# A fused two-layer transformer block on one Trainium2 core: the first attention takes its query chunks in the order 0, 3, 2, 1

## The chip, the cores and the metric

The kernel runs on one core of one Trainium2 chip, as one launch. The metric is the device time of that launch in microseconds (us). A core has engines that run their own queues and meet only at semaphores: TensorE (PE in the rows, PEld its weight loads), VectorE (DVE), ScalarE (ACT), GpSimd (POOL), and SyncE (SP), which here only issues transfers.

## The reference, cut to what matters

The input x has the shape (2, 2048, 256). The first layer is a "selective" attention with 16 heads of 16 features beside a mixture of experts; a second attention and a low-rank feed-forward follow. The change touches only the first attention, once its penalties FF are known:

```python
att = jnp.einsum('bhid,bhjd->bhij', q, k) / jnp.sqrt(jnp.float32(hd))
att = jnp.where(causal[None, None], att, neg_inf)
S = jax.nn.relu(att[:, 0])
...
FF = jnp.cumsum(S_shifted, axis=1)
att = att - FF[:, None]
...
att = jnp.where(keep[:, None], att, neg_inf)
y = jax.nn.softmax(att, axis=-1) @ v
```

An earlier stage has written FF to HBM twice, causal mask and `keep` folded in as a huge penalty: rows by query (`FFQ`) and turned, rows by key (`FFK`).

## The kernel before, in words

`selective_attention` works in **groups**: 4 heads of one chunk of 512 queries of one batch. There are 2 batches x 4 chunks x 4 head groups = 32 groups, numbered s. Because of the causal mask, chunk q needs the first 4(q+1) blocks of 128 keys: `njs[s]` is 4, 8, 12 or 16. One pair (group, key block J) is a **tile**; there are 320, numbered n. The last four tiles of a group lie on the diagonal and are narrower (512, 384, 256, 128 of the queries).

A tile goes through four engines. PE makes the scores of 4 heads, keys on partitions (`scores`, L1213). DVE subtracts the turned penalties `FFT` from head 0 (`subtract`, L1305). ACT copies heads 1 to 3 out of PSUM (`copy_scores`, L1159), and POOL subtracts `FFT` from these three in one instruction (L1079). ACT then takes the exponential of all 4 heads (L1174), and PE multiplies by the values (`product`, L1226). ACT's order is copy of tile n+1, then exponential of tile n.

The exponential needs each row's maximum, so each group has a second pass ahead of its tiles: PE makes the scores again, queries on partitions, in **units** (`max_chunk`, L1196: one head, 128 queries, up to 512 keys), and DVE subtracts the penalties `FF` and takes the maximum of each unit (L1282 and an accumulator read). A group of chunk q has 16(q+1) units. When all are in, DVE makes the negated maxima in three bf16 parts (`maxima`, L1287 to L1297), PE turns them (`turn_maxima`, L1203), ACT copies them (L1151) and issues a small transfer that appends them as rows to the queries (L1153). Only then can the group's scores begin: `scores` waits for `rows_loaded`.

The order is written out by hand. A table `plan` says which units of coming groups each tile carries: at most `BUDGET` = 5 per tile, while the last tile before a group takes whatever is left of that group. `ended[s]` is the tile that carries group s's last unit, and `turned_at[s]` the tile at whose end PE turns its maxima, never later than the last tile before the group. If that is the very last tile, the next group's scores stand behind the turn on PE (`at_once` is false).

The penalties of one chunk lie in SBUF once as `FF` (for the units) and once as `FFT` (for the tiles). `load_penalties` overwrites `FF` once the last unit of the chunk before is done; the first units of the next chunk are held back by the rule `there`. `load_turned` overwrites `FFT` block by block during the last group of a chunk. SP issues these, the queries and keys (`load_qk`, two groups ahead) and the values (`load_v`) in one queue, each with the waits that stand before it.

Of the kernel before, what the change touches and what calls it, by code (L numbers as in the profile page):

```python
# [985 lines left out]
def selective_attention(nc, c, QS0, KS0, V0, FFQ, FFK, Y0):  # L986
# [3 lines left out]

    NB, T, NH, HD = 2, 2048, 16, 16
# [6 lines left out]
    nq = lambda s: s % 16 // 4  # L998
# [10 lines left out]
    for n, (s, J) in enumerate(tiles):  # L1009
        last = J == njs[s] - 1  # L1010
        while ahead < NS:
# [3 lines left out]
            there = ahead % 4 or n >= ended[ahead - 1] + 2 * (nq(ahead) + 1)  # L1015
# [8 lines left out]
    turned_at = [-1] + [min(ended[s] + 1, first_tile[s] - 1) for s in range(1, NS)]  # L1024

    with ExitStack() as ctx:
# [3 lines left out]
        FF = sb("a0_FF", [P, 4, T])  # L1030
# [20 lines left out]
        ff_loaded = [sem(f"ff_loaded{t}") for t in range(4)]  # L1051
# [19 lines left out]
        def _(pool):  # L1071
            pool.memset(kg[ROWS:P, :, :, :], 1.0).then_inc(ones_set, 1)
            for n, (s, J) in enumerate(tiles):
                c0 = start_of(s, J)
                if s % 4 == 0:
                    pool.wait_ge(fft_loaded[J], fft_count(s, J))
                out = probs[:, n % 3, ND:GH, c0:CHUNK]
                pool.wait_ge(t_copied, n + 1)
                pool.tensor_tensor(out, out, FFT[:, J:J + 1, c0:CHUNK].broadcast_to([P, GH - ND, CHUNK - c0]), ALU.subtract).then_inc(t_added[1], 1)  # L1079

        @block.sync
        def _(sp):
# [36 lines left out]
            load_v(0)  # L1119
            load_v(1)  # L1120
            load_qk(2)
            for n, (s, J) in enumerate(tiles):
# [150 lines left out]
        def _(dve):  # L1273
            def max_chunk(s, k):
# [1093 lines left out]
```

## Time and profile before

| what | value |
|---|---|
| median of 3 runs | 5447.38 us (5447.28 to 5454.23) |
| profiled execution, its own time | 5458.74 us |
| its span in the trace | 5456.9 us |
| this stage in the trace | 2005 to 3534 us, 1529 us |
| first to last exponential of the stage | 1486 us |
| busy in the stage: PE, DVE, POOL, ACT | 1152, 1007, 968, 924 us |

The span is the time between the first and last instruction of one execution. Busy shares are averages over stretches with different limits, so the table only says that no engine fills this stage; POOL is at work 968 us of 1529. The mean granted clock of PE in the stage was 0.79 of its full 2.4 GHz.

### The profile page before, as it was taken

The page shows a single profiled execution, that of the slowest core. Times are in us where ns is not written, and L with a number is a line of the kernel's source. Part 1 is how long each engine was busy: PE and PEld are TensorE (multiplying, and loading weights), DVE is VectorE, ACT ScalarE, POOL GpSimd, SP SyncE. Part 2 cuts the span into 40 slices and gives each one's busy share as a digit, 9 for nine tenths or more (in the row PEclk, how much of TensorE's full clock was granted, in tenths as well). Part 3 has the DMA queues.
Part 4 walks back from the last instruction along what each step waited for, and adds up shares of the span by engine and source line. Part 5 has one row for each costly group of instructions (what it writes and reads, how often), then busy time and mean ns, then how long its engine had stood idle before and what let it go on. Part 6 is the DMA issues. An engine that isn't in the chain of part 4 may idle for free. (4 is left out here: it accounts for less than half of the span.)

```text
span 5456.9 us, 58963 instructions
## 1 busy us (share of the span) xinstructions
PE 3999.3 (73%) x20677; PEld 1783.9 (33%) x20677; DVE 3117.3 (57%) x7374; ACT 2377.0 (44%) x3095; POOL 2368.6 (43%) x1250
## 2 busy tenths in 40 slices
PE   4424867756777827777777778659968999999997
PEld 2202545544454612222222222134213333333333
DVE  4413776945695935677746778333335565555651
ACT  1005352644454413566664666724214444444443
POOL 0021101021101153566764666700117787787786
PEclk9766799976798955788876888879889999999998
DMA  4641212031212142422122331028230110101002
GB/s 163 213 163 46 71 39 105 21 116 47 77 34 92 44 152 73 108 68 75 43 79 67 76 109 39 26 89 286 90 126 13 36 36 26 49 15 34 20 3 101
DMA packets 258976, 418.58 MB, mean 77 GB/s; under 512 B 38112, under 2 KB 190172, under 8 KB 248336
## 3 DMA queue, kind: packets, MB, share of 16 engines
q1 hardware_dynamic: 234976, 297.07, 17.7%
q0 software_dynamic: 22096, 117.60, 5.9%
q8 instruction: 157, 2.57, 0.2%
q14 instruction: 115, 0.94, 0.1%
q10 hardware_dynamic: 1632, 0.39, 0.0%
HBM read 255.85 MB, written 158.55 MB: 76 GB/s over the span
## 5 line engine op out<-in xcount | busy, mean ns | idle before, releaser
L1079 POOL TENSOR_TENSOR a_probs<-a_probs,a_FFT 128x1536 f32<-128x1536 f32 (+1 forms) x320 | 947.3, 2967 | 551.3 <-ACT a_probs L1159 551.1
L1762 POOL TENSOR_TENSOR a_total<-a_total,a_probs 128x1024 f32<-128x1024 f32 x416 | 969.2, 2354 | 109.8 <-ACT a_probs L1807 109.0
L1807 ACT ACTIVATE a_probs<-a_t_ps 128x1024 f32<-128x1024 f32 x512 | 517.2, 1023 | 715.4 <-PE a_t_ps L1863 429.6
L1282 DVE CUSTOM_DVE_ANT_0 a_trash<-a_max_ps,a_FF 128x512 f32<-128x512 f32 (+3 forms) x1280 | 721.4, 606 | 93.6 <-PE a_max_ps L1196 84.5
L1196 PE MATMUL a_max_ps<-a_kg,a_qg 96*128 96x512 bf16 (+3 forms) x1280 | 471.4, 416 | 272.7 <-DVE a_part_max L1282 194.7
L1966 DVE TENSOR_REDUCE a_part_max<-a_max_ps 128x2 f32<-128x1024 f32 x362 | 443.8, 1226 | 314.0 <-PE a_max_ps L1840 312.3
L814 PE MATMUL e_count_ps<-s_FFT,ident_bf 128*128 128x256 bf16 (+1 forms) x2976 | 432.6, 297 | 229.1 <-DVE s_FFT L883 229.1
L1159 ACT ACTIVATE a_probs<-a_t_ps 128x1536 f32<-128x1536 f32 (+1 forms) x320 | 402.0, 1256 | 430.2 <-PE a_t_ps L1213 427.7
L1174 ACT ACTIVATE a_probs<-a_probs 128x2048 f32<-128x2048 f32 (+1 forms) x320 | 527.7, 1649 | 36.8 <-POOL a_probs L1079 36.4
L1858 PE MATMUL a_t_ps<-a_qg,a_kg 64*128 64x512 f32 x2048 | 527.5, 593 | 7.3 <-ACT a_probs L1807 4.6
L1840 PE MATMUL a_max_ps<-a_ks,a_qs 64*128 64x512 bf16 x2898 | 396.7, 380 | 123.8 <-DVE a_part_max L1966 69.8
L616 POOL COPY e_row_now<-e_row_index 128x1 uint32<-128x1 uint32 x26 | 23.2, 891 | 1044.2 <-PE e_y_ps L803 1044.2
L1213 PE MATMUL a_t_ps<-a_qg,a_kg 99*128 99x512 bf16 (+3 forms) x1280 | 412.1, 421 | 69.6 <-DMA a_qg<-a_nmT 53.5
L1305 DVE TENSOR_TENSOR a_probs<-a_t_ps,a_FFT 128x512 f32<-128x512 f32 (+1 forms) x320 | 195.6, 611 | 392.4 <-PE a_t_ps L1213 392.2
L814 PEld LDWEIGHTS e_count_ps<-s_FFT,ident_bf 128*128 128x128 bf16 x2976 | 278.1, 106 | 387.5 <-DVE s_FFT L883 301.6
L1226 PE MATMUL a_pv_ps<-a_probs,a_vg 128*32 128x512 f32 (+3 forms) x2560 | 365.3, 650 | 46.7 <-ACT a_probs L1174 46.4
L718 ACT ACTIVATE s_FFT<-s_upper,s_act_cand 128x512 bf16<-128x512 int16 (+3 forms) x248 | 337.7, 1362 | 8.1
L1196 PEld LDWEIGHTS a_max_ps<-a_kg,a_qg 96*128 96x128 bf16 x1280 | 133.0, 105 | 587.4 <-DVE a_part_max L1282 472.7
L788 PE MATMUL e_h_ps<-e_xsT,e_w 128*128 128x256 f32 x768 | 225.0, 423 | 117.2 <-ACT e_xsT L703 117.2
L883 DVE TENSOR_SCALAR s_FFT<-s_upper,s_cand 128x640 bf16<-128x640 int16 (+2 forms) x558 | 291.7, 553 | 13.0
L1840 PEld LDWEIGHTS a_max_ps<-a_ks,a_qs 64*128 64x128 bf16 x2898 | 119.6, 94 | 501.9 <-DVE a_part_max L1966 240.8
L1213 PEld LDWEIGHTS a_t_ps<-a_qg,a_kg 99*128 99x128 bf16 x1280 | 129.1, 109 | 446.3 <-issue 288.1
(289 smaller groups left out, 5565.0 us busy)
## 6 DMA issues: line engine op xcount, KB each, us to landing
a_FFT<-FFK SPq DMA_DIRECT2D x56, 256.0 KB, 4.9
a_qg<-QS SPq DMA_DIRECT2D x32, 384.0 KB, 8.3
a_kg<-KS SPq DMA_DIRECT2D x8, 1536.0 KB, 9.4
a_vg<-V SPq DMA_DIRECT2D x12, 1024.0 KB, 13.0
a_kg<-KS SPq DMA_DIRECT2D x8, 1152.0 KB, 7.8
XT<-l_ln_xt SPq DMA_DIRECT2D x16, 512.0 KB, 2.6
p_xt<-XT POOLq DMA_DIRECT2D x16, 512.0 KB, 4.1
V<-p_v SPq DMA_DIRECT2D x8, 1024.0 KB, 5.9
```

The source lines that it names most:

```text
L814: m = pe.matmul(count_ps[:, t, 0:w], c.ident_bf[:], marks[t][:, lo:lo + w], start=(lo == 0), stop=(lo + w == n_keys))
L1079: pool.tensor_tensor(out, out, FFT[:, J:J + 1, c0:CHUNK].broadcast_to([P, GH - ND, CHUNK - c0]), ALU.subtract).then_inc(t_added[1], 1)
L1159: act.activation(probs[:, n % 3, ND:GH, c0:CHUNK], t_ps[:, ND:GH, c0:CHUNK], ACT.Copy).then_inc(t_copied, 1)
L1174: act.activation(probs[:, n % 3, :, c0:CHUNK], probs[:, n % 3, :, c0:CHUNK], ACT.Exp).then_inc(exp_done, 1)
L1196: pe.matmul(max_ps[:, i % 2, 0:w], qg[0:ROWS, u, h, t * P:(t + 1) * P], kg[0:ROWS, u, h, ch * CHUNK:ch * CHUNK + w], start=True, stop=True ...
L1213: m = pe.matmul(t_ps[:, h, c0:CHUNK], kg[0:KR, u, h, J * P:(J + 1) * P], qg[0:KR, u, h, c0:CHUNK], start=True, stop=True)
L1282: dve.tensor_tensor_reduce(trash[:, i % 2, 0:w], max_ps[:, i % 2, 0:w], FF[:, t, ch * CHUNK:ch * CHUNK + w], 1.0, -BIG, ALU.subtract, ALU. ...
L1762: pool.tensor_tensor(total[:, s % 2, hs], before, probs[:, n % 3, hs], ALU.add).then_inc(added, 1)
L1807: act.activation(probs[:, n % 3, hs, :], t_ps[:, hs, :], ACT.Exp).then_inc(exp_done, 1)
L1840: m = pe.matmul(unit_ps(s, k, early)[:, odd, :], qs[rows, s % 2, qp, p, queries], ks[rows, kp, p, keys], start=(qp == 0 and kp == 0), stop ...
L1858: pe.matmul(t_ps[:, 2 * p + odd, :], kg[rows, w % 2, p, J * P:(J + 1) * P], qg[rows, s % NQ, p, :], start=True, stop=False)
L1966: dve.tensor_reduce(part_max[:, s % 2, :, p, t, ch], unit, AX.X, ALU.max).then_inc(max_done, 1)
```

## The change

Within a batch the chunks now come in the order 0, 3, 2, 1. `FF` gets a place of its own for chunk 0, so that its penalties and those of the chunk that follows can be in SBUF together; chunks 3, 2 and 1 share the other place. The rule `there` holds units back only ahead of chunks 2 and 1, by 3 and 2 tiles. POOL subtracts head by head: three instructions of one head instead of one of three. Maxima are turned two tiles after a group's last unit instead of one.

```diff
-    nq = lambda s: s % 16 // 4
+    ORDER = (0, 3, 2, 1)
+    nq = lambda s: ORDER[s // 4 % 4]
+    chunk = lambda s: s // 16 * 4 + nq(s)
...
-            there = ahead % 4 or n >= ended[ahead - 1] + 2 * (nq(ahead) + 1)
+            there = ahead % 4 or nq(ahead) in (0, 3) or n >= ended[ahead - 1] + 1 + nq(ahead)
...
-    turned_at = [-1] + [min(ended[s] + 1, first_tile[s] - 1) for s in range(1, NS)]
+    turned_at = [-1] + [min(ended[s] + 2, first_tile[s] - 1) for s in range(1, NS)]
...
-        FF = sb("a0_FF", [P, 4, T])
+        FF = sb("a0_FF", [P, (10 + 58) * P])
...
+        def ff(s, t):
+            q4 = nq(s)
+            at = (0 if q4 else 58 * P) + (4 * q4 * t + t * (t + 1) // 2) * P
+            return FF[:, at:at + (4 * q4 + t + 1) * P]
...
-                out = probs[:, n % 3, ND:GH, c0:CHUNK]
                 pool.wait_ge(t_copied, n + 1)
-                pool.tensor_tensor(out, out, FFT[:, J:J + 1, c0:CHUNK].broadcast_to([P, GH - ND, CHUNK - c0]), ALU.subtract).then_inc(t_added[1], 1)
+                for h in HEADS[1]:
+                    m = pool.tensor_tensor(probs[:, n % 3, h, c0:CHUNK], probs[:, n % 3, h, c0:CHUNK], FFT[:, J, c0:CHUNK], ALU.subtract)
+                m.then_inc(t_added[1], 1)
...
             def load_penalties(s):
-                if s:
-                    sp.wait_ge(max_done, first_unit[s])
+                if s >= 8 and nq(s) == 0:
+                    sp.wait_ge(max_done, first_unit[s - 12])
+                elif s >= 8:
+                    sp.wait_ge(max_done, first_unit[s - 4 if nq(s) == 3 else s])
...
             load_v(0)
+            load_penalties(4)
             load_v(1)
             load_qk(2)
...
-                for r in range(4, NS, 4):
-                    if ended[r - 1] == n - 1:
+                for r in range(8, NS, 4):
+                    if nq(r) and ended[(r - 4 if nq(r) == 3 else r) - 1] == n - 1:
                         load_penalties(r)
+                if s == 8 and J == 0:
+                    load_penalties(16)
...
-                    if J == 0:
-                        for new in range(njs[s], njs[s + 1]):
-                            load_turned(s + 1, new)
+                if s % 4 == 0 and J == 0 and s + 4 < NS and nq(s) == 0:
+                    if s:
+                        sp.wait_ge(t_added[0], n)
+                        sp.wait_ge(t_added[1], n)
+                    for new in range(njs[s], njs[s + 4]):
+                        load_turned(s + 4, new)
```

What the table `plan` gives, in units per tile: before, the tile ahead of the first group of chunks 1, 2 and 3 carries 22, 18 and 9 units, and eight groups of the first batch and seven of the second have their maxima turned in one of the last two tiles ahead of them. After, the tile ahead of chunk 3 carries 39 units, and no tile ahead of chunks 2, 1 or of the second batch's chunk 0 carries more than 5. Five groups of the first batch and four of the second have their maxima turned in one of the last two tiles.

PE in tiles 9 to 11 of the stage (the second to last tiles of group 2; `a_t_ps` are scores, `a_max_ps` units, `a_tr_ps<-ident_bf` the turn of maxima). Before:

```order
L1226 MATMUL a_pv_ps<-a_probs,a_vg 32x512 x4
L1213 MATMUL a_t_ps<-a_qg,a_kg 128x128 x4
L1226 MATMUL a_pv_ps<-a_probs,a_vg 32x384 x4
L1203 MATMUL a_tr_ps<-ident_bf,a_nm_parts 48x128
L1213 MATMUL a_t_ps<-a_qg,a_kg 128x512 x4
L1226 MATMUL a_pv_ps<-a_probs,a_vg 32x256 x4
```

After, at the same place:

```order
L1246 MATMUL a_pv_ps<-a_probs,a_vg 32x512 x4
L1233 MATMUL a_t_ps<-a_qg,a_kg 128x128
L1216 MATMUL a_max_ps<-a_kg,a_qg 128x512 x2
L1233 MATMUL a_t_ps<-a_qg,a_kg 128x128 x3
L1216 MATMUL a_max_ps<-a_kg,a_qg 128x512
L1216 MATMUL a_max_ps<-a_kg,a_qg 128x128
L1216 MATMUL a_max_ps<-a_kg,a_qg 128x512
L1246 MATMUL a_pv_ps<-a_probs,a_vg 32x384 x4
L1216 MATMUL a_max_ps<-a_kg,a_qg 128x512 x2
L1216 MATMUL a_max_ps<-a_kg,a_qg 128x256
L1216 MATMUL a_max_ps<-a_kg,a_qg 128x512 x2
L1246 MATMUL a_pv_ps<-a_probs,a_vg 32x256 x4
```

Ten units of group 4, the first of chunk 3, now stand in tiles 10 and 11, two of them between the scores of head 0 and those of heads 1 to 3.

PE where chunk 2 begins (group 8). Before, the end of the last tile of chunk 1:

```order
L1196 MATMUL a_max_ps<-a_kg,a_qg 128x384
L1196 MATMUL a_max_ps<-a_kg,a_qg 128x512 x3
L1226 MATMUL a_pv_ps<-a_probs,a_vg 32x256 x4
L1203 MATMUL a_tr_ps<-ident_bf,a_nm_parts 48x128
L1213 MATMUL a_t_ps<-a_qg,a_kg 128x512 x5
L1196 MATMUL a_max_ps<-a_kg,a_qg 128x512 x2
```

PE after, where chunk 2 gives way to chunk 1 (group 12), around its first scores:

```order
L1246 MATMUL a_pv_ps<-a_probs,a_vg 32x384 x4
L1223 MATMUL a_tr_ps<-ident_bf,a_nm_parts 48x128
L1233 MATMUL a_t_ps<-a_qg,a_kg 128x512 x4
L1246 MATMUL a_pv_ps<-a_probs,a_vg 32x256 x4
L1233 MATMUL a_t_ps<-a_qg,a_kg 128x512 x4
L1246 MATMUL a_pv_ps<-a_probs,a_vg 32x128 x4
L1233 MATMUL a_t_ps<-a_qg,a_kg 128x512 x4
```

Before, the turn of the group's own maxima stands directly ahead of its scores, behind the long run of units. After, the turn that stands there is that of group 13; group 12's was 14 tiles earlier.

POOL, from its first tile on. Before:

```order
L1079 TENSOR_TENSOR a_probs<-a_probs,a_FFT 128x1536
L1079 TENSOR_TENSOR a_probs<-a_probs,a_FFT 128x3x384
L1079 TENSOR_TENSOR a_probs<-a_probs,a_FFT 128x3x256
L1079 TENSOR_TENSOR a_probs<-a_probs,a_FFT 128x3x128
```

After:

```order
L1089 TENSOR_TENSOR a_probs<-a_probs,a_FFT 128x512 x3
L1089 TENSOR_TENSOR a_probs<-a_probs,a_FFT 128x384 x3
L1089 TENSOR_TENSOR a_probs<-a_probs,a_FFT 128x256 x3
L1089 TENSOR_TENSOR a_probs<-a_probs,a_FFT 128x128 x3
```

Each tile's one instruction has become three of a third of the columns, with one wait ahead of them and one signal behind.

## Rows read from the trace of the kernel before

**Rows 1.** The page's groups; columns: busy us, mean ns of one | idle before, ended by

```profile
L1079 POOL TENSOR_TENSOR a_probs<-a_probs,a_FFT 128x1536 f32<-128x1536 f32 (+1 forms) x320 | 947.3, 2967 | 551.3 <-ACT a_probs L1159 551.1
```

**Rows 2.** Busy by stretch, one for each chunk's four groups, chunks 0 to 3 twice

```profile
2042.00:2144.00 102.00, 70.57 (x281) 20.45 (x282) 51.84 (x194) 37.07 (x40) 33.96 (x17) 0.53 0.28 79
2144.00:2307.00 163.00, 128.09 (x551) 35.99 (x551) 106.14 (x350) 89.37 (x72) 90.35 (x33) 0.72 0.33 86
2307.00:2521.00 214.00, 166.81 (x805) 47.01 (x804) 159.92 (x492) 141.70 (x105) 146.66 (x50) 0.87 0.33 88
2521.00:2799.00 278.00, 215.00 (x1012) 57.93 (x1010) 187.48 (x538) 192.57 (x138) 201.04 (x65) 0.85 0.17 41
2799.00:2891.00 92.00, 64.80 (x276) 19.56 (x276) 49.50 (x175) 37.15 (x39) 35.23 (x16) 0.56 0.35 96
2891.00:3055.00 164.00, 128.93 (x559) 36.31 (x552) 106.71 (x351) 89.98 (x73) 91.19 (x34) 0.72 0.33 86
3055.00:3268.00 213.00, 165.86 (x798) 46.43 (x800) 159.09 (x491) 140.98 (x104) 145.65 (x48) 0.88 0.33 88
3268.00:3529.00 261.00, 197.33 (x970) 52.64 (x970) 163.89 (x461) 189.82 (x133) 197.94 (x64) 0.89 0.13 30
```

Columns of Rows 2: stretch and length in us; busy us (and instructions) of PE, PEld, DVE, ACT, POOL; granted clock of PE; share of the DMA engines; GB/s.

**Rows 3.** Groups of the stage with shapes apart; columns as Rows 1

```profile
L1079 POOL TENSOR_TENSOR a_probs<-a_probs,a_FFT 128x1536 f32<-128x1536 f32 x224 | 773.1, 3457 | 463.3 <-ACT a_probs L1159 463.2
L1282 DVE CUSTOM_DVE_ANT_0 a_trash<-a_max_ps,a_FF 128x512 f32<-128x512 f32 x896 | 585.0, 687 | 67.7 <-PE a_max_ps L1196 59.2
L1174 ACT ACTIVATE a_probs<-a_probs 128x2048 f32<-128x2048 f32 x224 | 426.8, 1906 | 32.9 <-POOL a_probs L1079 32.7
L1159 ACT ACTIVATE a_probs<-a_t_ps 128x1536 f32<-128x1536 f32 x224 | 324.5, 1449 | 337.0 <-PE a_t_ps L1213 336.1 <-ACT a_nmT L1151 0.8
L1305 DVE TENSOR_TENSOR a_probs<-a_t_ps,a_FFT 128x512 f32<-128x512 f32 x224 | 154.8, 691 | 274.0 <-PE a_t_ps L1213 274.0
L1282 DVE DVE_READ_ACCUMULATOR2_ANT a_part_max<- 128x1 f32 x1280 | 106.4, 83 | 0.0
L1282 DVE CUSTOM_DVE_ANT_0 a_trash<-a_max_ps,a_FF 128x128 f32<-128x128 f32 x128 | 36.5, 285 | 9.7 <-PE a_max_ps L1196 9.7
L1079 POOL TENSOR_TENSOR a_probs<-a_probs,a_FFT 128x384 f32<-128x384 f32 x32 | 32.0, 1001 | 50.1 <-ACT a_probs L1159 50.1
```

**Rows 4.** Busy in three shorter stretches; columns as Rows 2

```profile
2184.00:2194.00 10.00, 9.05 (x36) 2.70 (x35) 5.90 (x20) 7.10 (x5) 8.85 (x3) 0.52 0.65 150
2529.00:2567.00 38.00, 30.49 (x152) 8.24 (x151) 31.33 (x99) 29.24 (x18) 29.67 (x9) 1.00 0.18 40
3479.00:3521.00 42.00, 26.75 (x140) 6.28 (x144) 8.16 (x13) 38.23 (x25) 39.93 (x12) 0.92 0.02 4
```

**Rows 5.** ACT's timeline at the start of chunk 1: start us, length us, instruction

```profile
2115.47 0.63 ACT L1174 ACTIVATE a_probs<-a_probs 128x512 f32<-128x512 f32 x1 [0.23 <-POOL a_probs L1079]
2134.14 0.27 ACT L1151 ACTIVATE a_nmT<-a_tr_ps 48x128 bf16<-48x128 f32 x1 [18.05 <-PE a_tr_ps L1203]
...
2143.74 1.91 ACT L1174 ACTIVATE a_probs<-a_probs 128x2048 f32<-128x2048 f32 x1 [0.66 <-POOL a_probs L1079]
```

**Rows 6.** POOL and DVE on the timeline while group 15's maxima are made

```profile
2693.15 6.84 POOL L1079 TENSOR_TENSOR a_probs<-a_probs,a_FFT 128x1536 f32<-128x1536 f32 x2 [0.71 <-ACT a_probs L1159]
2693.16 3.48 DVE L1295 CAST a_nm_parts<-a_nm_rest 128x16 bf16<-128x16 f32 x1
...
2696.67 3.35 DVE L1297 TENSOR_TENSOR a_nm_parts<-a_nm_rest,a_nm_parts 128x16 bf16<-128x16 f32 x1
```

**Rows 7.** DMA issues by size, 2521 to 2600: count, KB each, us to landing

```profile
a_qg<-QS SPq DMA_DIRECT2D x2, 384.0 KB, 10.6
```

**Rows 8.** ACT's timeline from the first tile of group 2 to that of group 3

```profile
2087.84 1.91 ACT L1174 ACTIVATE a_probs<-a_probs 128x2048 f32<-128x2048 f32 x1 [1.24 <-POOL a_probs L1079]
...
2107.04 1.91 ACT L1174 ACTIVATE a_probs<-a_probs 128x2048 f32<-128x2048 f32 x1 [1.24 <-POOL a_probs L1079]
```

**Rows 9.** POOL's timeline late in the last group

```profile
3491.24 13.79 POOL L1079 TENSOR_TENSOR a_probs<-a_probs,a_FFT 128x1536 f32<-128x1536 f32 x4
```

More of the change, by code:

```diff
@@ L1050, in selective_attention @@
         ones_set = sem("ones_set")
-        ff_loaded = [sem(f"ff_loaded{t}") for t in range(4)]
+        ff_loaded = [[sem(f"ff_loaded{odd}{t}") for t in range(4)] for odd in range(2)]
         fft_loaded = [sem(f"fft_loaded{J}") for J in range(16)]
@@ L1062, in selective_attention @@
         block = ctx.enter_context(nc.Block())
+        def ff(s, t):
+            q4 = nq(s)
+            at = (0 if q4 else 58 * P) + (4 * q4 * t + t * (t + 1) // 2) * P
+            return FF[:, at:at + (4 * q4 + t + 1) * P]
         start_of = lambda s, J: max(0, J - 4 * nq(s)) * P
-        fft_count = lambda s, J: (s // 16 * (4 - J // 4) + nq(s) - J // 4 + 1) * 16
+        fft_count = lambda s, J: sum(J < 4 * (nq(4 * r) + 1) for r in range(s // 4 + 1)) * 16
         outputs_before = lambda s, J: s if J >= 1 else s - 1
@@ L1096, in load_penalties @@
             def load_penalties(s):
-                if s:
-                    sp.wait_ge(max_done, first_unit[s])
+                if s >= 8 and nq(s) == 0:
+                    sp.wait_ge(max_done, first_unit[s - 12])
+                elif s >= 8:
+                    sp.wait_ge(max_done, first_unit[s - 4 if nq(s) == 3 else s])
                 for t in range(4):
-                    n_keys = (4 * nq(s) + t + 1) * P
-                    sp.dma_start(FF[:, t, 0:n_keys], FFQ[s // 4, :, t, 0:n_keys]).then_inc(ff_loaded[t], 16)
+                    sp.dma_start(ff(s, t), FFQ[chunk(s), :, t, 0:(4 * nq(s) + t + 1) * P]).then_inc(ff_loaded[s // 4 % 2][t], 16)
             def load_turned(s, J):
                 c0 = start_of(s, J)
-                sp.dma_start(FFT[:, J, c0:CHUNK], FFK[s // 4, :, J, c0:CHUNK]).then_inc(fft_loaded[J], 16)
+                sp.dma_start(FFT[:, J, c0:CHUNK], FFK[chunk(s), :, J, c0:CHUNK]).then_inc(fft_loaded[J], 16)
             def store_y(s):
@@ L1279, in max_chunk @@
                 if s % 4 == 0 and h == 0 and ch == 0:
-                    dve.wait_ge(ff_loaded[t], (s // 4 + 1) * 16)
+                    dve.wait_ge(ff_loaded[s // 4 % 2][t], (s // 8 + 1) * 16)
                 dve.wait_ge(max_ready, i + 1)
-                dve.tensor_tensor_reduce(trash[:, i % 2, 0:w], max_ps[:, i % 2, 0:w], FF[:, t, ch * CHUNK:ch * CHUNK + w],
+                dve.tensor_tensor_reduce(trash[:, i % 2, 0:w], max_ps[:, i % 2, 0:w], ff(s, t)[:, ch * CHUNK:ch * CHUNK + w],
                                          1.0, -BIG, ALU.subtract, ALU.max, accum_out=part_max[:, h * 4 + t, ch:ch + 1]).then_inc(max_done, 1)
```

## The prediction

> **What bounds the kernel now.** I read the page's groups first. POOL's subtraction is busy 947 us and idle 551 us before its instructions, nearly all of it until ACT's copy of the scores arrives [rows 1]. So no engine is full; tiles arrive too late. Next I read busy time by stretch, one for each run of a chunk's four groups [rows 2]. The eight runs last 102, 163, 214, 278 us and then 92, 164, 213, 261 us, 1487 together; the same 16, 32, 48 and 64 tiles have POOL busy 34, 90, 147 and 201 us. Chunk 0 pays 6.4 us for a tile, chunk 3 pays 4.3.
>
> Then the pace inside a run. Where each tile carries 5 units, 9 tiles take 38 us, 4.2 each, with DVE busy 31.3 of 38 [rows 4]. From single durations [rows 3]: a unit of 512 columns costs DVE 0.687 + 0.083 = 0.77 us and one of 128 columns 0.285 + 0.083 = 0.37, so a unit of chunk 3 averages 0.72; five of them and DVE's own subtraction (0.69) make 4.29. Where tiles carry no units, 12 tiles need 39.9 us of POOL in 42 us, 3.46 each, which is POOL's one instruction of 3.457; ACT's copy and exponential make 1.449 + 1.906 = 3.36, just below. So a tile costs the larger of DVE's work and a floor set by POOL: 3.46 for a full one, 2.6, 1.9 and 1.1 for the diagonal ones (ACT's where larger).
>
> Adding that over the 320 tiles with the plan's units gives a **base** of 62, 129, 193, 242 us for the first batch's runs and 60, 129, 193, 242 for the second, 1249 in all. The measured runs hold 40, 34, 21, 36 and 32, 35, 20, 19 us more: 237 us of **rest**. That rest is what the change can move.
>
> The timeline shows its largest part. At the start of chunk 1 the last exponential of chunk 0 begins at 2115.47 and the next at 2143.74, 28.3 us later: the maxima reach ACT only at 2134.14, behind 22 units, and the chain from there (small transfer, scores, copy, POOL) takes 9.6 us [rows 5]. The units are not lost (they are in the base), the chain is. Each group whose maxima are turned in one of the last two tiles ahead of it pays one. The second part is the clock: it is 0.53 to 0.56 of full in the runs of chunk 0 and 0.72 in chunk 1, where such breaks are frequent, against 0.85 to 0.89 in chunks 2 and 3 [rows 2], and a 5-unit stretch in between at 0.52, which is the 1.2 GHz level, has 3 tiles in PE's 9 of 10 busy us [rows 4]; a full tile there took 5.8 us. The third: a cast of 16 columns that begins 0.01 us behind a POOL instruction lasts 3.48 us, and the next small operation 3.35, each as long as one POOL instruction [rows 6]. Others of the same form take 0.17. DVE's subtraction of a coming tile is queued behind them, and that tile came 4 us late.
>
> **The change, term by term.** All of it lies between 2005 and 3534 us of the profiled execution (5458.74 us; its span is 5456.9). The median is 11.4 us below that time; I take the difference off the median.
>
> *Order and plan.* After, only chunk 0's four groups and the one boundary inside chunk 3 have late maxima. Fifteen boundaries were late before, nine are after. Base, same rule, old floor: 82 + 260 + 174 + 106 in the first batch, 1241 in all, 8 less than before. So the order gains nothing in work; it gains in the rest. I size that run by run.
> - Chunk 0, first batch. Its four boundaries stay, three of about 10 us and, ahead of chunk 3, one behind 39 units. Those units are in the base (39 x 0.72 = 28 us; 22 before). To the old 40 us I add 1.5 us for the longer POOL part of four chains, and 2.5 us for keys that come late: load_qk(4) is issued near 2088, and queries and keys of this size land 10.6 us after the issue [rows 7], near 2098, while PE meets their first unit near 2092. PE stalls there 6 us, with the scores of heads 1 to 3 of tile 11 behind it; but the 19.2 us from group 2's to group 3's first exponential [rows 8] hold only 9.1 us of base and a chain on which this tile's units can be spent, so a good half is hidden. Rest 44. Second batch: 38, since its first groups are prepared during chunk 1, but groups 18 and 19 now have their turn in the very last tile.
> - Chunk 3: one boundary (turned two tiles ahead of group 5; groups of that kind show some 7 us), the rest at what groups 9 and 13 show, 2 to 4 us each: 18 and 18, against 36 and 19.
> - Chunk 2: no late boundary, 3.5 us a group for the outputs and the maxima: 14 and 14, against 21 and 20.
> - Chunk 1: 14 and 10, against 34 and 35. This is the largest gain, as every boundary there was late.
>
> The rest is then 44 + 18 + 14 + 14 + 38 + 18 + 14 + 10 = 170 us, 67 less than 237.
>
> *POOL head by head.* A POOL instruction costs 0.18 us plus 2.13 ns a column, from 3.457 us for 1536 and 1.001 for 384 [rows 3]. Three of 512 are 3 x 1.27 = 3.82, 0.37 more than one. Instructions in a row overlap a little: four take 13.79 us [rows 9], 0.04 less than 4 x 3.457. I take +0.27 to +0.3; the bounds are 0 (the 0.18 wholly hidden behind the instruction before) and 0.37. It counts only where POOL sets the pace, on some 84 tiles with under 3 units: with it the base is 83, 262, 178, 111 and 81, 262, 178, 111 us, 1265 instead of 1241, +24 us (0 to +33). In 5-unit tiles POOL has 38 - 29.7 = 8.3 us idle in 9 tiles, 0.9 each [rows 4], which covers it. Without that cover it would cost 0.3 x 236 = 71 us more. The gain is that a cast waits at most 1.27 us instead of 3.45: two waits make 2.5 us where DVE has 3.8 - 0.7 = 3.1 us free in a tile without units. That is in the 2 to 3.5 us a group above.
>
> A rule of the Trainium skill, GPSIMD Engine Reference (2.1 Instruction dispatch), speaks for a smaller price: dispatch costs tens of cycles an instruction. At 30 cycles of 1.2 GHz, an estimate from that page, two more dispatches are 0.05 us and the term +4 us, not +24. The rows have 0.18 us for what does not scale, so I keep theirs.
>
> *Turning one tile later* takes PE's wait for late casts away; it costs where it pushes a turn into the last tile (groups 3, 18, 19), which is counted. *FF's second place* costs no time; 3.8 MB of penalties and 3.1 MB of turned ones now load during chunk 0. In the old run of chunk 0 the DMA engines are busy 0.28 of the time [rows 2], and the tiles there need only small loads; I count 0, at worst 5 us. New penalties for chunks 2 and 1 have 3 and 2 tiles of lead, over 7 us.
>
> **Sum:** 1265 + 170 = 1435 us against 1249 + 237 = 1486. That is 51 to 52 us less, so 5447.4 - 52 = 5395 us.
>
> **The rivals.**
> - *The casts wait as long as before.* Three POOL instructions in a row, with no semaphore between, may hold DVE off for all three. Some 17 groups now have their maxima made just as a stretch without units begins, where POOL has no pause. For it: both operations of [rows 6] waited a whole instruction each. Against it: there the second POOL instruction followed with no gap either, and DVE's got in between. Price: up to 4 us, in about 6 of 10 cases as I count the old ones, 17 x 4 x 0.6 = 40 us. Time 5435. The page of the Trainium skill named above says (same section) that each of the engine's cores starts the next instruction as soon as its own share of the last is done, which would bear this rival out.
> - *Better than said:* the split wholly hidden (-24) and the rest of chunks 1 to 3 nearer to 2 us a group (-12): 5359.
> - *Slower: the clock.* After a break of 43 us ahead of chunk 3 PE could stay at 1.2 GHz, where a full 5-unit tile took 5.8 us instead of 4.2, in the longest dense run there is: 114 such tiles. Past 52 / 1.6 = 33 of them the change loses; at half of them it costs 91 us: 5486. For it: 0.72 after the break ahead of chunk 1. Against it: 0.85 in chunk 3 after a break of 18 us, and 1.00 within it [rows 2, 4].
>
> **How the numbers follow.** Forecast 0.63, casts 0.14, better 0.13, slower clock 0.06, something between 0.04. The forecast's own range is 5370 to 5425 (split 0 to +33, rest 20 either way). For 8 in 10 I reach to the better case and nearly to the casts: 5358 to 5433. What a measurement of this kernel can tell from no change is about 0.2%, 11 us. Faster 0.87, same 0.06 (half of the worse casts), slower 0.07.
>
> **What would show it.** Right: runs near 128, 280, 192, 126 us and 119, 280, 192, 121; POOL 1.27 us an instruction and 3.7 to 3.8 a tile where there are no units; casts never over 1.3 us; a gap of some 43 us ahead of chunk 3 in each batch; PE idle about 6 us for queries of group 4. Wrong: casts of 3.5 us, 5-unit tiles over 4.5 us at full clock, or a clock near 0.5 well into chunk 3.

## The result, and the profile after

| | before | changed |
|---|---|---|
| median, us | 5450.06 (12 executions, 5441.4 to 5454.53) | 5421.22 (12 executions, 5402.52 to 5434.83) |
| profiled execution, us | 5458.74 | 5410.0 |
| granted clock over its span | 0.852 | 0.863 |
| eight chunk runs together, us | 1487.0 | 1441.3 |

The ratio is 0.9947, with the interval [0.9935, 0.9959]: the change saves 29 us. The two profiled executions differ by more, 5458.74 - 5410.0 = 48.7 us, and 45.7 of these lie in the chunk runs.

The changed kernel's busy time by stretch, one for each chunk's four groups, now in the order 0, 3, 2, 1 (columns as in [rows 2]):

```profile
2040.00:2165.00 125.00, 87.53 (x312) 23.97 (x312) 73.35 (x260) 37.34 (x39) 38.35 (x47) 0.53 0.26 63
2165.00:2448.00 283.00, 225.26 (x1083) 62.04 (x1076) 222.54 (x666) 194.57 (x138) 220.06 (x194) 0.90 0.25 62
2448.00:2647.00 199.00, 152.92 (x755) 43.28 (x756) 137.02 (x396) 141.71 (x104) 158.71 (x144) 0.86 0.26 65
2647.00:2772.00 125.00, 93.27 (x503) 28.01 (x501) 83.56 (x252) 89.00 (x72) 100.09 (x98) 0.86 0.32 91
2772.00:2889.00 117.00, 82.78 (x309) 23.34 (x310) 71.13 (x239) 37.63 (x40) 39.77 (x49) 0.58 0.37 96
2889.00:3169.00 280.00, 223.42 (x1080) 61.68 (x1076) 220.88 (x666) 194.24 (x137) 219.51 (x193) 0.90 0.24 62
3169.00:3364.00 195.00, 146.93 (x758) 42.54 (x756) 137.03 (x396) 142.32 (x105) 159.55 (x145) 0.89 0.26 65
3364.00:3481.00 117.00, 86.10 (x446) 23.86 (x446) 62.38 (x175) 85.81 (x68) 95.63 (x93) 0.83 0.15 36
```

Against [rows 2], chunk 1 fell from 163 to 125 and from 164 to 117 us, and its clock rose from 0.72 to 0.86 and 0.83. Chunk 2 fell from 214 to 199 and from 213 to 195. Chunk 0 pays for it, 125 and 117 us instead of 102 and 92, and chunk 3 takes 283 and 280 instead of 278 and 261. To a tenth of a microsecond, from first to first exponential:

| chunk run | 0 | 3 | 2 | 1 | 0 | 3 | 2 | 1 |
|---|---|---|---|---|---|---|---|---|
| foretold | 128 | 280 | 192 | 126 | 119 | 280 | 192 | 121 |
| measured | 125.3 | 282.4 | 199.8 | 124.5 | 117.2 | 280.0 | 194.9 | 117.4 |

The group of POOL's subtractions on the changed kernel's page, which answers to [rows 1], and below it the same line in this stage with the full shape alone, which answers to the first row of [rows 3]:

```profile
L1089 POOL TENSOR_TENSOR a_probs<-a_probs,a_FFT 128x512 f32<-128x512 f32 (+2 forms) x960 | 1036.8, 1112 | 421.1 <-ACT a_probs L1179 419.5
```

```profile
L1089 POOL TENSOR_TENSOR a_probs<-a_probs,a_FFT 128x512 f32<-128x512 f32 x672 | 836.5, 1275 | 361.6 <-ACT a_probs L1179 360.6
```

An instruction of 512 columns takes 1.275 us, as worked out from two old shapes. POOL is busy 90 us more and idle 130 us less.

Ahead of chunk 3 stands the long gap. ACT's timeline there:

```profile
2126.44 0.63 ACT L1194 ACTIVATE a_probs<-a_probs 128x512 f32<-128x512 f32 x1 [0.51 <-POOL a_probs L1089]
2155.32 0.27 ACT L1171 ACTIVATE a_nmT<-a_tr_ps 48x128 bf16<-48x128 f32 x1 [28.25 <-PE a_tr_ps L1223]
...
2165.26 1.91 ACT L1194 ACTIVATE a_probs<-a_probs 128x2048 f32<-128x2048 f32 x1 [0.95 <-POOL a_probs L1089]
```

That is 38.8 us from one exponential to the next (foretold: some 43). The late queries of group 4 are there too, in PE's timeline:

```profile
2093.11 0.29 PE L1233 MATMUL a_t_ps<-a_qg,a_kg 99*128 99x128 bf16 x1
2098.08 1.04 PE L1216 MATMUL a_max_ps<-a_kg,a_qg 96*128 96x512 bf16 x2 [4.69 <-DMA a_qg<-QS]
```

PE idles 4.7 us behind the scores of head 0, where the prediction put 6.

What went other than foretold are the four small DVE operations that make the three bf16 parts. DVE and POOL on the changed kernel's timeline while group 10's maxima are made, at the start of group 9:

```profile
2496.44 0.20 DVE L1307 TENSOR_REDUCE a_neg_max<-a_part_max 128x16 f32<-128x48 f32 x1
...
2496.49 7.40 POOL L1089 TENSOR_TENSOR a_probs<-a_probs,a_FFT 128x512 f32<-128x512 f32 x6 [3.88 <-ACT a_probs L1179]
2496.68 1.12 DVE L1311 CAST a_nm_parts<-a_neg_max 128x16 bf16<-128x16 f32 x1
...
2497.83 1.19 DVE L1313 TENSOR_TENSOR a_nm_rest<-a_neg_max,a_nm_parts 128x16 f32<-128x16 f32 x1
...
2499.06 1.18 DVE L1315 CAST a_nm_parts<-a_nm_rest 128x16 bf16<-128x16 f32 x1
2500.28 1.20 DVE L1317 TENSOR_TENSOR a_nm_parts<-a_nm_rest,a_nm_parts 128x16 bf16<-128x16 f32 x1
...
2501.40 0.68 DVE L1325 TENSOR_TENSOR a_probs<-a_t_ps,a_FFT 128x512 f32<-128x512 f32 x1
2502.13 1.46 PE L1233 MATMUL a_t_ps<-a_qg,a_kg 99*128 99x512 bf16 x3 [4.48 <-DVE a_probs L1325]
```

POOL has six instructions in a row. No operation waits longer than one of them, but all four wait: 1.12 + 1.19 + 1.18 + 1.20 = 4.7 us. In [rows 6] two waited 6.8 us. The last row shows what this does: DVE's own subtraction is queued behind them, PE needs the score bank it frees, and PE stands still 4.5 us. It no longer waits at the turn of the maxima, but it waits.

A wait of PE is not yet time lost. ACT's exponentials around this place are the last of group 8 and the third of group 9:

```profile
2496.31 0.62 ACT L1194 ACTIVATE a_probs<-a_probs 128x512 f32<-128x512 f32 x1
...
2509.76 1.90 ACT L1194 ACTIVATE a_probs<-a_probs 128x2048 f32<-128x2048 f32 x1
```

The same two, and one row of PE between them, in a kernel of the experiments below that makes only one bf16 part, where this wait of PE is gone:

```profile
2484.57 0.62 ACT L1194 ACTIVATE a_probs<-a_probs 128x512 f32<-128x512 f32 x1
...
2491.01 0.94 PE L1258 MATMUL a_tr_ps<-ident,a_oT 128*128 128x128 f32 x4 [3.10 <-ACT a_oT L1183]
...
2498.00 1.90 ACT L1194 ACTIVATE a_probs<-a_probs 128x2048 f32<-128x2048 f32 x1
```

The first is 13.45 us long and the second 13.43: without the late subtraction PE waits 3.10 us for ACT's copy of the outputs instead. The small operations do cost time where the tiles carry 5 units. In chunk 3 the two tiles behind group 6's maxima take 8.4 and 5.8 us here and 5.0 and 4.2 with one part (from exponential to exponential).

The same four over the stage, in the changed kernel:

```profile
L1311 DVE CAST a_nm_parts<-a_neg_max 128x16 bf16<-128x16 f32 x32 | 28.2, 880 | 1.1
L1313 DVE TENSOR_TENSOR a_nm_rest<-a_neg_max,a_nm_parts 128x16 f32<-128x16 f32 x32 | 26.7, 834 | 1.1
L1315 DVE CAST a_nm_parts<-a_nm_rest 128x16 bf16<-128x16 f32 x32 | 26.0, 812 | 1.1
L1317 DVE TENSOR_TENSOR a_nm_parts<-a_nm_rest,a_nm_parts 128x16 bf16<-128x16 f32 x32 | 21.7, 679 | 1.1
```

and in the kernel before:

```profile
L1291 DVE CAST a_nm_parts<-a_neg_max 128x16 bf16<-128x16 f32 x32 | 33.4, 1045 | 1.1
L1293 DVE TENSOR_TENSOR a_nm_rest<-a_neg_max,a_nm_parts 128x16 f32<-128x16 f32 x32 | 12.0, 374 | 1.1
L1295 DVE CAST a_nm_parts<-a_nm_rest 128x16 bf16<-128x16 f32 x32 | 15.3, 479 | 1.1
L1297 DVE TENSOR_TENSOR a_nm_parts<-a_nm_rest,a_nm_parts 128x16 bf16<-128x16 f32 x32 | 16.7, 521 | 1.1
```

Undisturbed, each takes 0.17 us, 22 us for all 128. They cost DVE 77 us before and 103 after, although the split was to free them.

### The profile page after: what moved, and what is told of

It reads as the page before. It is cut to its first block and busy times, and to the rows that moved or that the text cites. A ratio compares the mean times of both kernels' runs of the same rounds, so it can differ in the third digit from the quotient of the medians.

```text
span 5408.3 us, 59612 instructions
## 1 busy us (share of the span) xinstructions
PE 3953.0 (73%) x20677; PEld 1772.6 (33%) x20677; DVE 3139.6 (58%) x7374; ACT 2380.5 (44%) x3095; POOL 2458.4 (45%) x1890
## 5 line engine op out<-in xcount | busy, mean ns | idle before, releaser
L1089 POOL TENSOR_TENSOR a_probs<-a_probs,a_FFT 128x512 f32<-128x512 f32 (+2 forms) x960 | 1036.8, 1112 | 421.1 <-ACT a_probs L1179 419.5
L1216 PE MATMUL a_max_ps<-a_kg,a_qg 96*128 96x512 bf16 (+3 forms) x1280 | 455.9, 403 | 279.0 <-DVE a_part_max L1302 185.9
L1233 PE MATMUL a_t_ps<-a_qg,a_kg 99*128 99x512 bf16 (+3 forms) x1280 | 393.7, 401 | 72.1 <-DMA a_qg<-a_nmT 31.3
L788 PE MATMUL e_h_ps<-e_xsT,e_w 128*128 128x256 f32 x768 | 222.6, 419 | 117.2 <-ACT e_xsT L703 117.2
L1894 PE MATMUL a_pv_ps<-a_probs,a_vg 128*32 128x512 f32 x2048 | 272.7, 605 | 2.3 <-ACT a_probs L1827 2.3
```

The costliest lines, as they stand in the source:

```text
L1089: m = pool.tensor_tensor(probs[:, n % 3, h, c0:CHUNK], probs[:, n % 3, h, c0:CHUNK], FFT[:, J, c0:CHUNK], ALU.subtract)
L1216: pe.matmul(max_ps[:, i % 2, 0:w], qg[0:ROWS, u, h, t * P:(t + 1) * P], kg[0:ROWS, u, h, ch * CHUNK:ch * CHUNK + w], start=True, stop=True ...
L1233: m = pe.matmul(t_ps[:, h, c0:CHUNK], kg[0:KR, u, h, J * P:(J + 1) * P], qg[0:KR, u, h, c0:CHUNK], start=True, stop=True)
```

## The experiments

Each ratio is to the kernel before, timed beside the other. "Runs" is the sum of the eight chunk runs in the one profiled execution of each kernel; that of the kernel before was 9 us above its median and that of the changed kernel 11 below, so differences of some 10 us between two rows of this column show nothing. The last two columns are rows of the waits over the whole stage: PE's wait at the turn of the maxima, and its wait for DVE's subtraction. About 7 us of the first is at the very start, in every kernel.

| kernel | ratio [interval] | runs, us | four small ops on DVE, us | PE waits at the turn | PE waits for DVE's subtraction |
|---|---|---|---|---|---|
| before | 1 | 1487.0 | 77.4 | 34.0 | 1.5 |
| split alone | 0.9985 [0.9973, 0.9997] | 1481.0 | 74.5 | 22.5 | 1.2 |
| turn alone | 1.0051 [1.0033, 1.0068] | 1510.3 | 92.5 | 13.3 | 31.6 |
| order alone | 0.9968 [0.9955, 0.9981] | 1457.8 | 123.3 | 45.5 | 1.9 |
| order + turn | 0.9954 [0.9937, 0.9971] | 1453.8 | 123.0 | 9.1 | 43.3 |
| order + split | 0.9948 [0.9931, 0.9966] | 1454.9 | 96.8 | 24.7 | 1.3 |
| changed (all three) | 0.9947 [0.9935, 0.9959] | 1441.3 | 102.6 | 9.2 | 19.0 |
| changed, one bf16 part | 0.9910 [0.9895, 0.9926] | 1422.6 | 27.5 | 7.3 | 3.2 |
| before, one bf16 part | 0.9927 [0.9908, 0.9947] | 1442.8 | 35.3 | 9.9 | 0.7 |

### One edit at a time, and two at a time

Order alone is the changed kernel with these two edits undone; the next kernels undo one of them, or make one of them alone in the kernel before:

```diff
-    turned_at = [-1] + [min(ended[s] + 2, first_tile[s] - 1) for s in range(1, NS)]
+    turned_at = [-1] + [min(ended[s] + 1, first_tile[s] - 1) for s in range(1, NS)]
...
-                for h in HEADS[1]:
-                    m = pool.tensor_tensor(probs[:, n % 3, h, c0:CHUNK], probs[:, n % 3, h, c0:CHUNK], FFT[:, J, c0:CHUNK], ALU.subtract)
-                m.then_inc(t_added[1], 1)
+                out = probs[:, n % 3, ND:GH, c0:CHUNK]
+                pool.tensor_tensor(out, out, FFT[:, J:J + 1, c0:CHUNK].broadcast_to([P, GH - ND, CHUNK - c0]), ALU.subtract).then_inc(t_added[1], 1)
```

**Order alone.**

> The new chunk order and FF's second place alone; POOL one instruction a tile, maxima turned one tile after the last unit. Theory (the order removes late boundaries, the split costs 24 us and buys shorter port waits): no split cost, but casts wait up to 3.45 us each in some 17 groups; 30 to 45 us below before, ratio 0.992 to 0.9945, runs of chunks 1 and 2 shorter as in the changed kernel, casts of 3.4 us in them. Rival (the split and the later turn carry the gain): within 10 us of before, ratio 0.998 to 1.002.

Measured 0.9968, 17 us below before, so between what the theory and the rival said. The order brings the larger part of the 29 us, but not all that I had put on it. It also raises the small operations from 77 to 123 us: more groups make their maxima where tiles carry no units and POOL has no pause.

**Split alone.**

> The kernel before with POOL head by head alone. Theory: 82 tiles with few units at a floor of 3.8 instead of 3.46 cost up to 24 us, and shorter casts give back some 10 to 20; 0 to 15 us slower, ratio 1.000 to 1.003. Rival (the split carries the gain through the casts): 15 to 30 us faster, ratio 0.9945 to 0.997.

Measured 0.9985, 8 us faster, outside both: even in the old order the split gains a little more than it costs.

**Turn alone.**

> The kernel before with maxima turned two tiles after the last unit instead of one, nothing else. Theory: PE no longer stands before late casts (up to 4 us in some six groups), but groups 3, 10 to 12 us each where the turn is pushed into the last tile (3, 9, 18, 19, 25) pay 0 to 4 us more; within 10 us of before, ratio 0.998 to 1.002. Rival (the later turn carries the gain): 15 us or more faster, ratio under 0.997.

Measured 1.0051, 28 us slower, outside both. First, the wait does not go away. PE of the kernel before at group 11's maxima, made during group 10:

```profile
2439.45 0.30 PE L1203 MATMUL a_tr_ps<-ident_bf,a_nm_parts 128*48 128x128 bf16 x1 [4.52 <-DVE a_nm_parts L1297]
```

DVE and PE of the kernel with the turn alone, same place in the program:

```profile
2444.36 3.36 DVE L1293 TENSOR_TENSOR a_nm_rest<-a_neg_max,a_nm_parts 128x16 f32<-128x16 f32 x1
2447.76 0.17 DVE L1295 CAST a_nm_parts<-a_nm_rest 128x16 bf16<-128x16 f32 x1
2447.97 0.18 DVE L1297 TENSOR_TENSOR a_nm_parts<-a_nm_rest,a_nm_parts 128x16 bf16<-128x16 f32 x1
2448.06 0.68 DVE L1305 TENSOR_TENSOR a_probs<-a_t_ps,a_FFT 128x512 f32<-128x512 f32 x1
...
2448.80 1.46 PE L1213 MATMUL a_t_ps<-a_qg,a_kg 99*128 99x512 bf16 x3 [5.12 <-DVE a_probs L1305]
```

PE passes the turn, issues the next score, and waits 5.12 us for the subtraction that stands behind the same small operations. Over the stage the two waits make 34.0 + 1.5 = 35.5 us before and 13.3 + 31.6 = 44.9 with the turn moved. But at this place nothing is lost by it: the slowest tile there takes 7.7 us, from exponential to exponential, in both kernels.

The 28 us lie elsewhere; the same steps of ACT show where the eight runs became 23 us longer. The turns of groups 6, 13, 22 and 29 now fall into one of the last two tiles ahead of them, and the starts of these groups take 9 us more. Groups 6, 9 and 10 and their fellows of the second batch, 22, 25 and 26, take another 22 us more, and some 8 are won in other places. In groups 6 and 22 the small operations of the next group now meet POOL's subtraction (0.77, 0.18, 3.32 and 2.54 us, where each took under 0.2 before); what holds up groups 9, 10, 25 and 26 was not taken apart.

**Order and turn, no split.**

> The changed kernel with POOL's one instruction a tile back. Theory: floor 3.46 instead of 3.8 on 84 tiles, 24 us less, against casts that again wait 3.4 us and delay DVE's next subtraction; the two nearly cancel, within 12 us of the changed kernel, ratio to before 0.992 to 0.996. Rival (the split is what makes the new order pay): 25 us or more slower than the changed kernel, ratio 0.999 or more.

Measured 0.9954 against 0.9947: the same within the intervals, as the theory had it. The waits of this kernel (engine, tile and line, what it waits for; us in total, times, longest):

```profile
PE a_t_ps L1232 <- DVE a_probs L1324: 43.3, 15, 6.8
PE a_tr_ps L1222 <- DVE a_nm_parts L1316: 9.1, 3, 7.4
```

and of the changed kernel, with the split:

```profile
PE a_t_ps L1233 <- DVE a_probs L1325: 19.0, 9, 4.5
PE a_tr_ps L1223 <- DVE a_nm_parts L1317: 9.2, 3, 7.5
```

The split takes 24 of these 52 us of waiting away. The runs are 12.5 us shorter with it, the medians 4, which is under the spread; that POOL's longer tiles take the rest back fits this, but was not measured apart.

**Order and split, no turn.**

> The changed kernel with maxima turned one tile after the last unit again; order and split stay. The sixth corner of the three parts. Theory (the later turn pays only where a group's maxima are made in tiles without units, and there it saves up to 4 us while casts are late; with POOL split the casts are late by less): 0 to 8 us slower than the changed kernel, ratio to before 0.9945 to 0.9965, the two runs of chunk 2 between 200 and 206 us. Rival (the turn is worth as much with the split as without it): 10 us or more slower than the changed kernel, ratio 0.997 or more, runs of chunk 2 at 209.

Measured 0.9948, as with the turn; that and chunk 2 at 204.3 and 206.3 us are the theory's case. The two waits make 24.7 + 1.3 = 26.0 us without the later turn and 28.2 with it. In the profile it shortens the runs by 13.6 us, in the medians by nothing. The steps of ACT show a gain and a price: with the later turn groups 9, 10, 25 and 26 together are 18 us shorter, and the starts of groups 3, 5, 18, 19 and 21, whose turn is pushed into one of the last two tiles, take 12.5 us more (without the split 17 shorter and 15 more).

### What the small operations are worth

**One bf16 part instead of three.** The second and third part of the maxima stay zero, so the softmax subtracts a coarser maximum; three of four small operations of each group are left out.

```diff
-                dve.tensor_copy(nm_parts[:, 0], neg_max[:]).then_inc(nm_steps, 1)
-                dve.wait_ge(nm_steps, s * 4 + 2)
-                dve.tensor_tensor(nm_rest[:], neg_max[:], nm_parts[:, 0], ALU.subtract).then_inc(nm_steps, 1)
-                dve.wait_ge(nm_steps, s * 4 + 3)
-                dve.tensor_copy(nm_parts[:, 1], nm_rest[:]).then_inc(nm_steps, 1)
-                dve.wait_ge(nm_steps, s * 4 + 4)
-                dve.tensor_tensor(nm_parts[:, 2], nm_rest[:], nm_parts[:, 1], ALU.subtract).then_inc(nm_ready, 1)
+                dve.tensor_copy(nm_parts[:, 0], neg_max[:]).then_inc(nm_ready, 1)
...
+            dve.memset(nm_parts[:, 1:3], 0.0).then_inc(nm_steps, 1)
```

> The changed kernel with the negated maxima in one bf16 part instead of three: of DVE's four small operations behind the reduction only the first cast is left; the other two parts are set to zero once. (The rows subtracted are then rounded maxima, the same for all keys of a row, which the division by the row's sum cancels.) Theory (four small operations that each wait for one POOL instruction of 1.2 us, up to 4.7 us a group, are on the path of most groups, and clock drops follow some of them): 2 to 3.5 us a group in 26 groups, 50 to 90 us below the changed kernel, ratio to before 0.978 to 0.986. Rival (DVE has room in tiles without units, so only its few groups in 5-unit stretches gain): 10 to 25 us below the changed kernel, ratio 0.990 to 0.993.

Measured 0.9910, so 20 us below the changed kernel; the rival's case. Nearly all of it lies in chunk 3, where DVE sets the pace: its runs fell from 282.4 and 280.0 to 270.7 and 273.7 us. Part of that is the clock: the four tiles behind group 8's maxima took 26.6 us in the changed kernel, at a granted clock of 0.56 (2383 to 2410), and 21.2 here, at 0.84 (2379 to 2400). Chunk 2 fell from 199.8 to 196.4 us in the first batch and rose from 194.9 to 196.4 in the second, although PE's wait for the subtraction shrank from 19.0 to 3.2 us.

**The same in the old order.**

> The kernel before with the negated maxima in one bf16 part (first cast only; the other two parts zero), nothing else. Theory (what the small operations cost depends on whether POOL has pauses when they come; in the old order only some six groups find POOL without one): of 77 us spent in the four operations some 45 go, about half of it on the path; 15 to 30 us below before, ratio 0.9945 to 0.997. Rival (the operations cost the same in either order, so the part alone gives what it gave the changed kernel, or more as waits are three times as long): 35 us or more below before, ratio under 0.9935.

Measured 0.9927, 40 us below the kernel before, the rival's case: three tiny DVE operations in each group held more time than the whole change gained. In the old order they cost more than in the new one, although DVE spent less in them (77 against 103 us). By the steps of ACT the runs became 44 us shorter. 20 of these lie in five tiles, each behind the small operations of one group (11, 15, 17, 27, 31) that had taken 6.5 to 7.6 us in all, and 13 at the starts of the fifteen groups with a late turn.

### Ways on from the changed kernel

**DVE takes two heads** in tiles without dense units, so that POOL's part there is two instructions:

```diff
-        HEADS = (range(0, ND), range(ND, GH))
+        late = lambda s: turned_at[s] >= first_tile[s] - 2
+        nd = lambda n: 2 if n == 0 or len(plan[n - 1]) < 3 or (tiles[n][1] == 0 and late(tiles[n][0])) else 1
+        heads_of = lambda n: (range(0, nd(n)), range(nd(n), GH))
```

> The changed kernel with two heads on DVE and two on POOL wherever the tile before carries fewer than 3 units, and in the first tile of a group whose maxima are turned late; one and three elsewhere. Theory (POOL's 3.8 us is the floor of these 84 tiles; with two heads POOL needs 2.55 and ACT's copy and exponential 1.0 + 1.9 = 2.95): 0.6 to 0.85 us on some 80 tiles and 1.5 us on nine late chains, 40 to 80 us below the changed kernel, ratio to before 0.980 to 0.987. Rival (those tiles are held by ACT, outputs and casts more than by POOL): under 20 us below the changed kernel, ratio 0.991 or more.

Measured 0.9902 [0.9886, 0.9918], 25 us below the changed kernel: between the rival's 20 and the theory's 40.

**Both**, two heads and one bf16 part.

> Both together: one bf16 part of the maxima, and two heads on DVE where units are few. Theory: the two remove different things (waits for the port, and the floor), so they add up to nine tenths or more: 80 to 150 us below the changed kernel, ratio to before 0.967 to 0.980. Rival (both free the same time of DVE and POOL in tiles without units): no more than 15 us below the better of the two.

Measured 0.9858 [0.984, 0.9877], 49 us below it, where the two alone give 20 and 25: they add up, as the theory had it, but to less than its 80, since each alone gave less than foretold.

**An even plan.** At most 4 units in a tile of chunks 2 and 1, three parts and one head as in the changed kernel:

```diff
-            room = len(plan[n]) < BUDGET
-            near_enough = ahead <= s + 1 or (ahead == s + 2 and J >= 2)
+            room = len(plan[n]) < (BUDGET if nq(s) in (0, 3) else 4)
+            near_enough = ahead <= s + 1 or (ahead == s + 2 and J >= (2 if nq(s) == 0 else 3))
```

> The changed kernel with at most 4 units a tile in chunks 2 and 1 (5 in chunks 0 and 3), and units two groups ahead from the fourth tile of a group on instead of the third. Theory (a tile costs the larger of DVE's work and POOL's floor of 3.7 to 3.8 us, so units spread evenly under that floor are free, while 5 in one tile and none in the next are not): base 1239 instead of 1265, 20 to 30 us below the changed kernel, ratio to before 0.989 to 0.991, full tiles with 4 units at 3.8 us. Rival (tiles in chunks 2 and 1 are held by the order of work on PE at group starts, not by the base): within 8 us of the changed kernel.

Measured 0.9874 [0.9859, 0.9889], 40 us below the changed kernel and more than foretold. Tiles with 4 units come every 3.7 us, and chunk 2 takes 183.5 us twice instead of 199.8 and 194.9.

**All three.**

> One bf16 part, two heads on DVE where units are few, and the even plan. Theory: the even plan leaves fewer tiles without units, so it takes part of what two heads gave (about 84 such tiles become about 50); 5 to 20 us below the one with the first two, ratio to before 0.982 to 0.985. Rival (they add up in full): 25 us or more below it, ratio 0.981 or less.

Measured 0.9714 [0.9697, 0.9732], median 5301.83 us. This is the best kernel here; it beats both, the kernel before by 2.9%. The sum of the steps would be 49 + 40 = 89 us below the changed kernel, and it is 127. Its chunk 3 and chunk 2 of the first batch by stretch:

```profile
2169.00:2430.00 261.00, 208.80 (x1084) 59.72 (x1084) 213.58 (x651) 191.33 (x138) 212.84 (x186) 0.97 0.26 66
2430.00:2601.00 171.00, 135.46 (x757) 39.76 (x756) 127.94 (x385) 137.34 (x104) 149.11 (x137) 0.97 0.30 77
```

The even plan alone:

```profile
2173.00:2449.00 276.00, 216.17 (x1076) 60.92 (x1074) 221.32 (x664) 194.59 (x138) 219.97 (x193) 0.93 0.25 64
2449.00:2632.00 183.00, 143.30 (x756) 41.21 (x756) 133.89 (x396) 140.55 (x103) 158.26 (x145) 0.91 0.28 71
```

The granted clock is 0.97 in both, against 0.93 and 0.91 here and 0.90 and 0.86 in the changed kernel. Fewer breaks go with a faster clock. That the clock makes up the 38 us above the sum is not shown, and chunk 3 speaks against it: its clock rose too, but its gains nearly add up (23 and 11 us for the two steps, 37 for both). In the profiled runs the surplus is 49 us, and 43 of them lie in chunks 2 and 1. There the small operations now stand in tiles with 4 units, where DVE works some 3.5 of 3.7 us by [rows 3] and has next to nothing free. ACT's steps behind group 14's maxima, the even plan alone:

```profile
2674.99 1.91 ACT L1194 ACTIVATE a_probs<-a_probs 128x2048 f32<-128x2048 f32 x1 [0.43 <-POOL a_probs L1089]
...
2683.25 1.90 ACT L1194 ACTIVATE a_probs<-a_probs 128x2048 f32<-128x2048 f32 x1
```

and all three:

```profile
2643.19 1.91 ACT L1196 ACTIVATE a_probs<-a_probs 128x2048 f32<-128x2048 f32 x1 [0.46 <-POOL a_probs L1091]
...
2646.90 1.91 ACT L1196 ACTIVATE a_probs<-a_probs 128x2048 f32<-128x2048 f32 x1 [0.78 <-POOL a_probs L1091]
```

The tile takes 8.3 us with three parts and 3.7 with one. Behind the maxima of groups 10, 11, 14, 15, 26, 27, 30 and 31 two tiles each take 33 us less in all than with the even plan alone, while one part gave nothing at these groups in the changed kernel. So the small operations are the nearer cause: leaving three of four out is worth more once the plan is even. How the 38 us divide between this, the clock and the second head is open, as the even plan was not run with one part alone.

**All three, POOL unsplit.** The last kernel with one POOL instruction in each tile.

> The one before with POOL's one instruction a tile (of three heads, or of two) in place of one for each head. With a single cast a group left, the split has one wait to shorten and still costs 0.37 us a tile where POOL sets the pace. Theory: the split is then a loss; 5 to 20 us below the one with the split. Rival (a cast that waits 3.4 us still costs more than the floor): 5 us or more above it.

Measured 0.9766 [0.9752, 0.978]: 26 us slower than with the split, the rival's case, so my theory that the split had become a loss falls. The one cast that is left, with the split:

```profile
L1315 DVE CAST a_nm_parts<-a_neg_max 128x16 bf16<-128x16 f32 x32 | 25.9, 811 | 1.1
```

and without it:

```profile
L1314 DVE CAST a_nm_parts<-a_neg_max 128x16 bf16<-128x16 f32 x32 | 62.8, 1962 | 1.1
```

That is 37 us less on DVE with the split, in a kernel whose maxima are mostly made in tiles with 4 or 5 units.

## Why the prediction was right or wrong

- **The bound and the base: right.** Full tiles with 5 units stayed near 4.2 us and full tiles without units, away from the start of a group, came at 3.7 to 4.0, about as foretold. The eight runs were foretold at 1438 us by their list (1435 by the sum, 3 apart by rounding and the first entry of the list) and measured at 1441.3; that sum hides errors of both signs, +8 and +3 in chunk 2, +2 and 0 in chunk 3 and -3, -2, -2 and -4 in the runs of chunks 0 and 1. That they nearly cancel is luck.
- **The order: right in kind.** Chunk 1 gains most, chunk 0 pays, chunk 3 keeps its clock (0.90), so the rival of the slow clock is out. The order alone brought 17 of the 29 us. What the sum left out is that the order makes the small operations dearer on DVE, from 77 to 123 us; it stood in the rival of the casts alone. The turned penalties that now load during chunk 0 are 2.75 MB and not 3.1, as the blocks on the diagonal are narrower; they were counted at 0 either way.
- **The price of the split: right for one tile** (1.275 us an instruction; six in a row take 7.40 us, so a tile's three 3.70 and not 3.457, +0.24 for the foretold +0.27 to +0.3). The smaller price of 0.05 us a tile, from 30 cycles a dispatch, is out. What the term comes to over the stage, 24 us in the sum, no run shows apart from the gain. **Its gain: wrong in form.** "Casts never over 1.3 us" held wherever a cast met POOL's subtraction. But the step "two waits make 2.5 us where DVE has 3.1 free" failed: four operations wait, 4.7 us, which is over what is free. In chunk 2, where it was counted, this cost little, as the kernel with one part shows (3.4 us less in one run, 1.5 more in the other). It cost time in chunk 3, where DVE has nothing free (11.7 and 6.3 us); the 18 us of rest put down for each of these runs covered it. The 8 and 3 us too much in chunk 2 stay open. 5 of the 8 lie in group 11, which took 50.1 us at a granted clock of 0.72, while group 27 with the same plan took 44.8 at 0.92. The rival of casts that wait as long as before is out by the rows of the small operations.
- **"Turning one tile later takes PE's wait for late casts away": wrong.** The wait went from the turn to DVE's subtraction. The prediction itself said that this subtraction is queued behind the casts, and did not draw the conclusion. Alone the step costs 28 us, in part by starts that became late and by casts that met POOL. With order and split it gives 18 us in four groups and takes 12.5 at five starts, and is worth nothing that the medians show.
- **Late queries: right** in place and size (4.7 and 4.3 us for 6).
- **Taking the difference off the median: this mis-sized the total.** The prediction saw that the profiled execution was 11.4 us above its median, and made nothing of it in the difference. The sum said 51 to 52 us; the profiled executions differ by 48.7, the medians by 29. Of the 20 us between, 5458.74 - 5450.06 = 8.7 are the execution before, slower than its median, and 5421.22 - 5410.0 = 11.2 are the one after, faster than its own. The changed kernel's executions lie 32 us apart, the old one's 13, and go with the granted clock (0.862 at 5402.52 us, 0.856 at 5434.83). The forecast of 5395 was 26 us too low, though the result is inside its range of 5358 to 5433: these 20, 3 in the sum itself, and 3 because the median before came out at 5450.06 and not at 5447.38. Which execution gets profiled is chance; the 20 us are no fault of the mechanism.

On the small operations the Trainium skill, SBUF — State Buffer (Who interferes with whom), says that whoever issues first holds the port pair which DVE and GpSimd share for its whole instruction, and the other blocks fully, for a cast in a two-port mode as for a DVE operation with two SBUF inputs beside a GpSimd instruction that reads SBUF. The rows agree: 1.12 to 1.20 us behind pieces of 1.275, 3.48 and 3.35 behind pieces of 3.457. The same section says that an operation with at most one SBUF input, outside the two-port modes, stays free of it, and the units, which read one operand from PSUM, took 0.686 us after and 0.687 before [rows 3].

## What to carry to other kernels

When a wait is taken away by moving the instruction that waits, look at what stands behind the late work on the engine that is late: if the mover needs that too, the wait only changes its name. Price a wait by the steps between tiles with and without it, not by its length. Count short operations that share a port with a long one by their number, each as one whole instruction of the other engine, ask in what tile they stand, as they cost most where their own engine has nothing free, and first ask which of them can go. Make forecasts from a profiled execution against profiled executions, and set its distance from the median into the range.

## What the hardware showed that I had not expected

- A DVE operation of 16 columns that takes 0.17 us alone got in between two POOL instructions that follow each other with no semaphore between, but only one at a time: four in a row were stretched to 1.12, 1.19, 1.18 and 1.20 us behind six POOL instructions (7.40 us).
- Shorter POOL instructions shortened 32 single casts from 62.8 to 25.9 us in total, and the kernel by 26 us, although POOL's own work grew from 885.0 to 965.3 us in that stage.
- The granted clock of the same work went from 0.90 to 0.97 in chunk 3 and from 0.86 to 0.97 in chunk 2 as breaks were taken out.
- The same small operations cost next to nothing in one tile and over 4 us in another: 13.45 us with four of them and 13.43 with one at the start of group 9, 8.3 against 3.7 us behind group 14's maxima in the even plan.
